# Edge biases seeded into the accumulation banks by ScalarE, and transpositions in another chain's bank

## The chip, the cores and the metric

The kernel runs on all 8 cores of one Trainium2 chip. Each core takes 16 of the 128 graphs (a graph is 128 nodes by 128 features) and holds all weights; the cores exchange nothing. The metric is the device time of the slowest core, in microseconds.

## The reference, cut to what matters

Four residual layers follow one another, each on `h = relu(layernorm(x))`. The change touches the first:

```
h    = max(layernorm(x), 0)
origin = where(adj <= 0, adj, 1)
msg_in  = (einsum('mn,bnd->bmd', origin * adj,   h) + edge_bias)     * sigmoid(h @ gate_weight + bias_gate)
msg_out = (einsum('mn,bnd->bmd', origin.T * adj, h) + out_edge_bias) * sigmoid(h @ out_gate_weight + out_bias_gate)
msg_loop = h * sigmoid(h @ loop_gate)
x = x + relu(msg_in + msg_out + msg_loop)
```

Then come a graph convolution with three masks of `adj` (`z` and `sem` below), two plain graph convolutions followed by LSTMs over windows of 1, 2, 3 and 4 nodes, and an attention layer.

## The kernel before, in words

A core's 16 graphs are four **chains** of four graphs (`GB = 4`, `CHAINS = 4`). A chain's tiles are 128x512, and it owns two PSUM banks, `bankA[c]` and `bankB[c]`. In the stage `pair` chains 0 and 1, and 2 and 3, run together as one pair with their four banks.

Work is cut into named steps. `STEPS` lists, by stage and engine, the steps in the order in which one chain runs them; each adds one to the chain's semaphore of that stage and engine, and `after(stage, engine, c, step)` waits for its place in the list. `PLAN` gives each step a start for each chain. `program_order` sorts an engine's steps by these numbers, and the sorted list is the engine's program: the numbers only order the instructions. Constants are steps of a stage `const` and sit in the same queues.

The first layer's steps for chain c, in the stage `front`:

- VectorE `st0`, `ag0`, `ve0` (L619, L624, L628, L629): statistics of the input; POOL `rs0` (L510, a power of -0.5, with the constant `half` of L540) and `nb0` (L513); ScalarE `h0`: four ReLUs (L806), one for each graph.
- TensorE `hT` (L922): four transpositions into `bankA[c]`; ScalarE `hT` (L823) copies them to SBUF. TensorE `gates` (L947): three gate columns for each graph into `bankB[c]`. VectorE `gz` (L643) adds the gates' bias, ScalarE `tanh` (L826), VectorE `g` (L648).
- TensorE `in` and `out` (L958, L960): the edge bias comes into the bank by two identity matmuls, with the high and the low part of the bias (`ebH`, `ebL`, made by VectorE at L555 and L558), and the matmul with `a_in` or `a_out` (two passes) adds to it.
- ScalarE `u1` (L819): the incoming message times its gate; VectorE `e` (L654) adds the loop message, `u` (L661) the outgoing one, `x1` (L667) the residual. Then follow `st1` to `h1`, `h1H` (L814), `h1L` (L640) and the z-products (L972), and `sem` (L979, L983).

At the start TensorE runs `warm0`, 8 matmuls on a tile of ones (L930), then `colsum` (L935), which waits for the load of the graph tile (adjacency and edge biases, one DMA), then `warm1`, 13 more. SyncE issues all loads in one order, which the change leaves alone.

In an LSTM step of the stage `pair`, `3.0xig` and `3.0xfo` are the input products of window 3, step 0, gates i and g, and o (f and o in later steps; L1016, L1018, L1024); `3.1rig`, `3.2rfo` and so on are the recurrent ones (L1030). ScalarE reads the gates at L846. `3.1xig` writes the banks of i and g again and so waits for ScalarE's `3.0g`.

## Time and profile before

| | |
|---|---|
| median of 3 runs (lowest, highest) | 161.53 us (160.56, 162.1) |
| profiled execution, its own time | 160.52 us |
| span of its slowest core (core 3); of all cores | 158.6 us; 155.8 to 158.6 |
| busy, share of the span: TensorE, VectorE, ScalarE, POOL | 94%, 78%, 75%, 18% |
| chain that ended last: PE, ACT, DVE | 60%, 18%, 13% |
| matmul records; ScalarE; VectorE instructions | 929; 321; 429 |

The span runs from a core's first to its last instruction; the time also holds what lies around it. PE is TensorE's matmuls, PEld its weight loads, DVE VectorE, ACT ScalarE, POOL GpSimd, SPq the DMA-issuing queue of SyncE. A record's duration includes its pipeline: the next instruction of the queue can start before it ends. Tile names in the rows are those of the program, where one tile has several names the first (`e` stands for hT, `u` for u1, `z` for several LSTM tiles).

### The profile page before, as it was taken

The numbers are of one execution on the slowest core, as the hardware profiler recorded it, in microseconds if no ns is written. First come the engines' busy times: TensorE is split into PE (matmuls) and PEld (weight loads), VectorE is DVE, ScalarE is ACT, GpSimd is POOL, SyncE is SP. The second block draws the span as 40 slices with busy tenths as digits, with TensorE's granted clock in tenths as the row PEclk, the third lists the DMA queues.
The fourth block names the chain that finished last, engine by engine and source line by source line (L and its number), as shares of the span: only waits on it lengthen the run. The fifth ranks groups of instructions, "written<-read, shape, count | busy, mean of one in ns | idle before, by whom it ended". The sixth has DMA issues, their size and how long they took to land.

```text
span 158.6 us, 2871 instructions; the slowest of 8 cores (155.8 to 158.6 us)
## 1 busy us (share of the span) xinstructions
PE 148.5 (94%) x929; PEld 123.5 (78%) x929; DVE 123.3 (78%) x429; ACT 119.7 (75%) x321; POOL 29.1 (18%) x52
## 2 busy tenths in 40 slices
PE   3898999999999999999999999999999999899991
PEld 1345666689899998888999987779899988767770
DVE  3573799979948454869958889699697998997894
ACT  3126779998596738899968677666869999999990
POOL 2430264140730863000000000000000030323000
PEclk9999999999999999999999999999999999999998
DMA  4789800000000000000000000000000000000025
GB/s 86 180 192 200 308 17 0 0 6 0 0 6 0 0 0 4 0 0 0 0 4 0 0 2 0 0 4 0 2 0 4 0 2 0 4 0 2 26 75 165
DMA packets 7183, 5.12 MB, mean 32 GB/s; under 512 B 768, under 2 KB 6144, under 8 KB 7168
## 3 DMA queue, kind: packets, MB, share of 16 engines
q1 hardware_dynamic: 7168, 4.94, 12.1%
q8 instruction: 7, 0.11, 0.3%
q14 instruction: 8, 0.07, 0.1%
HBM read 3.89 MB, written 1.05 MB: 31 GB/s over the span
## 4 chain that ended last, share of the span: by engine, by line
PE 60%; ACT 18%; DVE 13%; DMA 3%; POOL 2%; issue 2%; SPq 1%; DVEq 0%; POOLq 0%
PE bank L1030 14%; ACT h L806 8%; PE bank L1024 8%; PE bank L1016 8%; PE bank L1018 8%; PE bank L983 3%; DMA graph_t<-in_graph 3%; PE bank L930 3%; PE bank L991 2%; PE bank L1010 2%; DVE xin L779 2%; PE bank L1005 2%; ACT u L819 2%; PE bank L972 2%; ACT z L846 2%
## 5 line engine op out<-in xcount | busy, mean ns | idle before, releaser
L846 ACT ACTIVATE z<-bank,gb 128x128 f32<-128x128 f32 (+3 forms) x102 | 42.1, 463 | 9.5 <-PE bank L1030 7.8
L1030 PE MATMUL bank<-e,WhhT 128*128 128x128 f32 (+2 forms) x160 | 29.9, 333 | 0.6 <-DVE e L720 0.6
L510 POOL TENSOR_TENSOR rs<-ve,half 128x4 f32<-128x4 f32 x16 | 17.3, 1078 | 50.2 <-DVE ve L629 45.2
L1030 PEld LDWEIGHTS bank<-e,WhhT 128*128 128x128 f32 x160 | 23.1, 191 | 4.2 <-DVE e L720 1.2
L1016 PE MATMUL bank<-hH,WihH 128*128 128x256 f32 (+2 forms) x72 | 22.2, 326 | 0.0
L806 ACT ACTIVATE h<-x,nb,rs 128x128 f32<-128x128 f32 x48 | 20.1, 490 | 2.1 <-POOL nb L513 2.1
L1018 PE MATMUL bank<-hH,WihL 128*128 128x256 f32 (+2 forms) x72 | 20.5, 300 | 0.0
L1024 PE MATMUL bank<-hL,WihH 128*128 128x256 f32 (+2 forms) x72 | 17.1, 300 | 0.0
L1018 PEld LDWEIGHTS bank<-hH,WihL 128*128 128x128 f32 x72 | 13.6, 189 | 0.6
L1016 PEld LDWEIGHTS bank<-hH,WihH 128*128 128x128 f32 x72 | 13.6, 189 | 0.6
L1024 PEld LDWEIGHTS bank<-hL,WihH 128*128 128x128 f32 x72 | 11.6, 188 | 0.7 <-DVE hL L737 0.2
L522 POOL MEMSET wh<- 128x4 f32 x4 | 0.4, 105 | 63.8 <-DVE e L703 63.8
L983 PEld LDWEIGHTS bank<-mats,z 128*128 128x128 f32 x96 | 11.3, 192 | 0.2
L983 PE MATMUL bank<-mats,z 128*128 128x128 f32 x96 | 11.4, 275 | 0.0
L806 ACT ACTIVATE h<-xin,nb,rs 128x128 f32<-128x128 f32 x16 | 6.6, 491 | 5.9 <-POOL nb L513 5.9
L619 DVE BATCH_NORM_STATS2 st<-x 128x6 f32<-128x128 f32 x48 | 10.4, 279 | 0.2
L930 PE MATMUL bank<-warm 128*128 128x512 bf16 x21 | 8.2, 567 | 2.5 <-DVE warm L538 2.5
L695 DVE SCALAR_TENSOR_TENSOR wh<-z 128x128 f32<-128x128 f32 (+2 forms) x20 | 7.2, 359 | 4.0 <-ACT z L846 4.0
L846 ACT ACTIVATE e<-bank,gb 128x128 f32<-128x128 f32 (+2 forms) x20 | 8.5, 425 | 1.0 <-PE bank L1030 0.9
L720 DVE SCALAR_TENSOR_TENSOR u<-z,tc 128x512 f32<-128x512 f32 (+3 forms) x14 | 7.2, 515 | 2.1 <-ACT tc L854 1.5
L830 ACT ACTIVATE z<-bank 128x384 f32<-128x384 f32 x16 | 7.5, 487 | 0.8 <-PE bank L972 0.7
L695 DVE SCALAR_TENSOR_TENSOR e<-z 128x512 f32<-128x512 f32 (+3 forms) x14 | 6.5, 469 | 2.1 <-ACT z L846 2.1
(143 smaller groups left out, 340.1 us busy)
## 6 DMA issues: line engine op xcount, KB each, us to landing
...
```

What stands on the lines that cost most here:

```text
L510: g.tensor_tensor(rs[c][:, :], ve[c][:, 0, :], half[:, :], ALU.pow).then_inc(done, 1)
L619: ins = v.bn_stats(st[c][:, b, :], src[c][:, b, :])
L695: v.scalar_tensor_tensor(out=(ig_ if s else cc)[:, 0:n], in0=ti_[:, 0:n], scalar=1.0, in1=tg_[:, 0:n], op0=ALU.add, op1=ALU.mult).then_inc ...
L806: ins = a(dst[c][:, b, :], src[c][:, b, :], ACT.Relu, bias=nb[c][:, b:b + 1], scale=rs[c][:, b:b + 1])
L830: a(z[c][:, b, :, :], (bankA, bankB)[b % 2][c][:, 0:3 * P].rearrange("p (k n) -> p k n", k=3), ACT.Copy).then_inc(done, 1)
L846: return a(dst, src, ACT.Tanh, bias=gb[:, p - 1, which:which + 1], scale=(1.0 if which == G else 0.5) * (1.0 if p == 1 else 0.5))
L930: ins = mm_(bankB[-1][:, :], warm[:, 0:P], warm[:, :], start=True, stop=True)
L983: ins = mm_(bankA[c][:, b * P:(b + 1) * P], z[c][:, b, k, :], semW[:, k, :], start=False, stop=k == 2, skip_group_check=True)
L1016: mm_(dst, high[:, which * P:(which + 1) * P], xH, start=which in opens, stop=False, skip_group_check=True)
L1018: ins = mm_(dst, low[:, which * P:(which + 1) * P], xH, start=False, stop=False, skip_group_check=True)
L1024: ins = mm_(dst, high[:, which * P:(which + 1) * P], xL, start=False, stop=closes, skip_group_check=True)
L1030: ins = mm_(dst, weights[:, which * P:(which + 1) * P], x_, start=False, stop=True, skip_group_check=True)
```

## The change

For chains 0 and 1 the incoming edge bias, and for all four chains the outgoing one, are copied by ScalarE straight into the bank (`inb0`, `inb1`, `outb`), and the matmul with `a_in` or `a_out` adds to what lies there. Chains 2 and 3 keep the two identity matmuls for `in`. `warm0` now writes all eight banks once, and starts with `warm` as VectorE's first step. The transpositions and the gates of a chain go to `bankT[c]`, the `bankA` of chain 2, 3, 0 or 1, so `bankA[c]` and `bankB[c]` can hold their biases; chains 2 and 3 wait for that bank to be free. `in` stands ahead of `gates`. The first two graphs of chain 0 are normalised by steps of their own (`fst`, `fag`, `fve`, `frs`, `fnb`, `fh0`). `ebH` and `ebL` are half as wide. All of `PLAN` has new numbers, so the order differs on every engine; no operation behind the front is added or removed.

```diff
 STEPS = {
     "const": {
         "pe": ["warm0", "colsum", "warm1"],
-        "act": ["semH", "W1H", "Wg0H", "W2H"],
-        "dve": ["identr", "warm", "half", "ebH", "out0", "in0", "colsum", "rsL", "out1", "ebL", "in1", "a_in",
-                "a_out", "W4H", "biasH", "gb", "bgH", "biasL", "bgL", "gbO", "W3H", "gbIF", "w2", "w2r", "w2b", "w1",
-                "w1r", "maskr"],
-        "pool": ["ones", "zero", "ident", "dg", "sem0", "sem1", "semL", "Wg0L", "W4L", "W1L", "W2L", "W3L"],
+        "act": ["inb0", "inb1", "fh0", "Wg0H", "semH", "W1H", "W2H"],
+        "dve": ["warm", "fst", "fag", "identr", "ebH", "out0", "out1", "in0", "fve", "colsum", "half", "rsL", "ebL",
+                "in1", "a_out", "a_in", "biasH", "biasL", "W4H", "gb", "gbIF", "bgH", "bgL", "W3H", "gbO", "w2",
+                "w2r", "w1", "w1r", "w2b", "maskr"],
+        "pool": ["zero", "ident", "ones", "frs", "fnb", "sem0", "dg", "sem1", "semL", "Wg0L", "W1L", "W3L", "W4L",
+                 "W2L"],
     },
     "front": {
-        "pe": ["hT", "gates", "in", "out", "z0", "z1", "z2", "z3", "sem"],
-        "act": ["h0", "hT", "tanh", "u1", "h1", "h1H", "z0", "z1", "z2", "z3", "h2"],
+        "pe": ["hT", "in", "gates", "out", "z0", "z1", "z2", "z3", "sem"],
+        "act": ["outb", "h0", "hT", "tanh", "u1", "h1", "h1H", "z0", "z1", "z2", "z3", "h2"],
         "dve": ["st0", "ag0", "ve0", "gz", "g", "e", "u", "x1", "st1", "ag1", "ve1", "h1L", "x2", "st2", "ag2", "ve2"],
         "pool": ["rs0", "nb0", "rs1", "nb1", "rs2", "nb2"],
     },
...
 PLAN = {
     "pe": {
         "const": {
-            "warm0": (2390,), "colsum": (6400,), "warm1": (6822,),
+            "warm0": (1370,), "colsum": (6400,), "warm1": (6822,),
...
-            "hT": (9731, 13517, 17723, 22407), "gates": (11305, 15511, 19959, 24171),
-            "in": (12193, 16399, 20847, 25059), "out": (13957, 18163, 22847, 26383),
+            "hT": (10216, 14133, 18219, 22848), "in": (11648, 14573, 18659, 24144),
+            "gates": (12582, 16286, 20839, 25468), "out": (15429, 19983, 23288, 26356),
...
-            "3.0xig": (86363, 97010), "3.0xfo": (87288, 99315), "3.1xig": (88608, 99778), "3.1xfo": (89533, 100703),
-            "3.1rig": (90459, 101698), "3.1rfo": (91582, 102822), "3.2xig": (93562, 105341),
-            "3.2xfo": (94815, 106266), "3.2rig": (95883, 107191), "3.2rfo": (98191, 108315),
+            "3.0xig": (86717, 98328), "3.0xfo": (88498, 99253), "3.1xig": (88962, 100573), "3.1xfo": (89887, 101499),
+            "3.1rig": (90813, 102424), "3.1rfo": (91936, 103547), "3.2xig": (93916, 105913),
+            "3.2xfo": (94841, 106838), "3.2rig": (96080, 107763), "3.2rfo": (97204, 108887),
...
-            "semH": (19724,), "W1H": (22380,), "Wg0H": (35571,), "W2H": (48817,),
+            "inb0": (6400,), "inb1": (7996,), "fh0": (9205,), "Wg0H": (18091,), "semH": (22613,), "W1H": (37262,),
+            "W2H": (50807,),
...
-            "h0": (7512, 11411, 15627, 20621), "hT": (10573, 14779, 19227, 23049),
-            "tanh": (13049, 17309, 22272, 26273), "u1": (13719, 18167, 23546, 30738),
+            "outb": (6932, 7464, 15900, 20530), "h0": (10417, 12347, 17451, 22081),
+            "hT": (11850, 15403, 20032, 23490), "tanh": (13898, 17984, 23043, 30269),
+            "u1": (14343, 18973, 23988, 31214), "h1": (25047, 27265, 32273, 41515),
...
+            "warm": (750,), "fst": (3760,), "fag": (5597,), "identr": (5729,), "ebH": (6400,), "out0": (6536,),
+            "out1": (6790,), "in0": (6994,), "fve": (7131,), "colsum": (7419,), "half": (7707,), "rsL": (7824,),
+            "ebL": (8028,), "in1": (9009,), "a_out": (9477,), "a_in": (9681,), "biasH": (10660,), "biasL": (12848,),
+            "W4H": (31095,), "gb": (34602,), "gbIF": (39520,), "bgH": (39785,), "bgL": (42478,), "W3H": (45692,),
...
+            "zero": (750,), "ident": (988,), "ones": (1394,), "frs": (7915,), "fnb": (8959,), "sem0": (10339,),
...
-        ebH, ebL = sb("ebH", [2, P], F32R), sb("ebL", [2, P], F32R)
+        ebH, ebL = sb("ebH", [P], F32R), sb("ebL", [P], F32R)
...
+        OTHER = (2, 3, 0, 1)
+        bankT = [bankA[k] for k in OTHER]
...
+        FIRST = range(0, 2)
+        def graphs_of(tag, c):
+            return range(2, GB) if (tag, c) == ("0", 0) else range(GB)
...
+            def scale(c, graphs):
+                of = span_of(graphs)
+                return g.tensor_tensor(rs[c][:, of], ve[c][:, 0, of], half[:, of], ALU.pow)
+            def shift(c, graphs):
+                of = span_of(graphs)
+                return g.tensor_tensor(nb[c][:, of], ve[c][:, 1, of], rs[c][:, of], ALU.mult)
...
+                if step == "frs":
+                    pool.wait_ge(*after_const("dve", "half", "fve"))
+                    scale(0, FIRST).then_inc(done, 1)
+                if step == "fnb":
+                    pool.wait_ge(*after_const("pool", "frs"))
+                    shift(0, FIRST).then_inc(done, 1)
...
-                    v.tensor_copy(ebH[:, :, :], edge_biases).then_inc(done, 1)
+                    v.tensor_copy(ebH[:, :], edge_biases[:, 0, :]).then_inc(done, 1)
                 if step == "ebL":
                     dve.wait_ge(*after_const("dve", "ebH"))
-                    v.tensor_tensor(ebL[:, :, :], edge_biases, ebH[:, :, :], ALU.subtract).then_inc(done, 1)
+                    v.tensor_tensor(ebL[:, :], edge_biases[:, 0, :], ebH[:, :], ALU.subtract).then_inc(done, 1)
...
+                if step == "fh0":
+                    act.wait_ge(*after_const("pool", "fnb"))
+                    normed_relus(h, xin, 0, FIRST).then_inc(done, 1)
+                elif step in ("inb0", "inb1"):
+                    act.wait_ge(loaded["graph"], 16)
+                    act.wait_ge(*after_const("pe", "warm0"))
+                    a(as_b(bankA[int(step[3])]), over_b(edge_biases[:, 0, :]), ACT.Copy).then_inc(done, 1)
+                elif step == "semH":
                     act.wait_ge(*after_const("pool", "dg", "sem0", "sem1"))
                     a(a_semH[:, :, :], a_sem[:, :, :], ACT.Copy).then_inc(done, 1)
...
+                if step == "outb":
+                    act.wait_ge(loaded["graph"], 16)
+                    act.wait_ge(*after_const("pe", "warm0"))
+                    a(as_b(bankB[c]), over_b(edge_biases[:, 1, :]), ACT.Copy).then_inc(done, 1)
                 if step in ("h0", "h1", "h2"):
-                    normed_relu(h, (xin, x1, x2)[int(step[1])], "front", c, step[1], done)
+                    normed_relu(h, (xin, x1, x2)[int(step[1])], "front", c, step[1], done,
+                                graphs_of(step[1], c))
...
-                    a(flat(hT[c]), bankA[c][:, :], ACT.Copy).then_inc(done, 1)
+                    a(flat(hT[c]), bankT[c][:, :], ACT.Copy).then_inc(done, 1)
...
+                touched = bankA[0:2] + bankB + bankA[2:4]
                 if step in WARM:
                     pe.wait_ge(*after_const("dve", "warm"))
                     for _ in range(WARM[step]):
-                        ins = mm_(bankB[-1][:, :], warm[:, 0:P], warm[:, :], start=True, stop=True)
+                        ins = mm_(touched[_][:, :] if step == "warm0" else bankA[2][:, :], warm[:, 0:P], warm[:, :], start=True, stop=True)
                     ins.then_inc(done, 1)
                 if step == "colsum":
                     pe.wait_ge(*after_const("pool", "ones"))
...
                     pe.wait_ge(*after_const("dve", "rsL"))
+                    if c == 0:
+                        pe.wait_ge(*after_const("act", "fh0"))
+                        transposes(bankT[c], h[c], FIRST)
                     pe.wait_ge(*after("front", "act", c, "h0"))
-                    transposes(bankA[c], h[c]).then_inc(done, 1)
+                    if c >= 2:
+                        pe.wait_ge(*after("front", "act", OTHER[c], "u1"))
+                    transposes(bankT[c], h[c], graphs_of("0", c)).then_inc(done, 1)
                 if step == "gates":
                     pe.wait_ge(loaded["gate"], 16)
                     pe.wait_ge(*after("front", "act", c, "hT"))
                     for b in range(GB):
-                        ins = mm_(bankB[c][:, 3 * b:3 * b + 3], hT[c][:, b, :], gvec, start=True, stop=True)
-                    ins.then_inc(done, 1)
+                        ins = mm_(bankT[c][:, 3 * b:3 * b + 3], hT[c][:, b, :], gvec, start=True, stop=True)
+                    ins.then_inc(done, 1)
+                if step == "in":
+                    if c < 2:
+                        pe.wait_ge(*after_const("act", f"inb{c}"))
+                    else:
+                        pe.wait_ge(*after_const("dve", "identr", "ebL"))
+                        pe.wait_ge(*after("front", "dve", OTHER[c], "gz"))
+                        for t in (ebH, ebL):
+                            mm_(as_b(bankA[c]), identr[:, :], over_b(t[:, :]), start=t is ebH, stop=False,
+                                skip_group_check=True)
+                if step == "out":
+                    pe.wait_ge(*after("front", "act", c, "outb"))
                 if step in ("in", "out"):
                     dst, w = {"in": (bankA, a_in), "out": (bankB, a_out)}[step]
-                    pe.wait_ge(*after_const("dve", "identr", "ebL"))
-                    if step == "in":
-                        pe.wait_ge(*after("front", "act", c, "hT"))
-                    else:
-                        pe.wait_ge(*after("front", "dve", c, "gz"))
-
-                    for t in (ebH, ebL):
-                        mm_(as_b(dst[c]), identr[:, :], over_b(t[:, step == "out", :]), start=t is ebH, stop=False)
+                    if c == 0:
+                        pe.wait_ge(*after_const("act", "fh0"))
+                    pe.wait_ge(*after("front", "act", c, "h0"))
                     pe.wait_ge(*after_const("dve", "a_" + step))
-                    mm_(dst[c][:, :], w[:, :], flat(h[c]), start=False, stop=True).then_inc(done, 1)
+                    mm_(dst[c][:, :], w[:, :], flat(h[c]), start=False, stop=True, skip_group_check=True
+                        ).then_inc(done, 1)
...
                     pe.wait_ge(*after("front", "act", c, "h1H"))
+                    if b == 0 and c < 2:
+                        pe.wait_ge(*after("front", "dve", OTHER[c], "gz"))
```

## Rows read from the trace of the kernel before

**Rows 1.** Busy time by stretch of core 3: us, then each engine's busy us (records)

```profile
11.85:30.00 18.15, 16.76 (x82) 10.91 (x80) 14.59 (x76) 14.70 (x42) 6.35 (x9) 1.00 0.41 115
...
44.00:122.00 78.00, 77.84 (x512) 70.18 (x511) 58.57 (x137) 59.49 (x142) 8.55 (x10) 1.00 0.01 1
122.00:158.60 36.60, 31.45 (x224) 26.36 (x222) 31.23 (x124) 30.93 (x105) 5.32 (x12) 0.98 0.10 30
```

**Rows 2.** Spans by core

```profile
core 3: 158.6 us, clock 0.996
...
core 7: 157.4 us, clock 0.995
```

**Rows 3.** Timeline of TensorE's start, core 3, then 7: start, us, operation

```profile
2.53 3.59 PE L930 MATMUL bank<-warm 128*128 128x512 bf16 x8 [2.53 <-DVE warm L538]
6.70 0.77 PE L935 MATMUL bank<-graph_t,ones 128*128 128x128 f32 x2 [0.58 <-DMA graph_t<-in_graph]
7.26 4.59 PE L930 MATMUL bank<-warm 128*128 128x512 bf16 x13
11.69 0.60 PE L922 MATMUL bank<-ident,h 128*128 128x128 f32 x4
...
7.29 0.46 PE L935 MATMUL bank<-graph_t,ones 128*128 128x128 f32 x2 [1.30 <-DMA graph_t<-in_graph]
7.59 2.97 PE L930 MATMUL bank<-warm 128*128 128x512 bf16 x13
10.39 0.60 PE L922 MATMUL bank<-ident,h 128*128 128x128 f32 x4
```

**Rows 4.** Chain of waits and timeline around chain 0's messages, core 3

```profile
13.07 1.02 PE bank L947 x8
14.09 0.57 PE bank L958 x2
14.66 0.88 PE bank L960 x2
...
14.59 0.17 DVE L648 TENSOR_SCALAR gg<-gt 128x12 f32<-128x12 f32 x1 [0.29 <-ACT gt L826]
15.56 1.14 ACT L819 ACTIVATE u<-bank,gg 128x128 f32<-128x128 f32 x4 [1.00 <-PE bank L960]
16.83 1.14 DVE L654 SCALAR_TENSOR_TENSOR u<-h,gg,u 128x128 f32<-128x128 f32 x4 [1.30 <-ACT u L819]
```

**Rows 5.** Timeline of ScalarE, core 3

```profile
7.38 1.65 ACT L806 ACTIVATE h<-xin,nb,rs 128x128 f32<-128x128 f32 x4 [5.30 <-POOL nb L513]
...
28.47 0.62 ACT L814 ACTIVATE hH<-h 128x512 fp32r<-128x512 f32 x1
28.99 1.64 ACT L806 ACTIVATE h<-x,nb,rs 128x128 f32<-128x128 f32 x4
```

**Rows 6.** Timeline of POOL, core 3

```profile
6.05 1.02 POOL L510 TENSOR_TENSOR rs<-ve,half 128x4 f32<-128x4 f32 x1 [4.38 <-DVE half L540]
7.15 0.20 POOL L513 TENSOR_TENSOR nb<-ve,rs 128x4 f32<-128x4 f32 x1
...
32.33 1.42 POOL L510 TENSOR_TENSOR rs<-ve,half 128x4 f32<-128x4 f32 x1 [3.77 <-DVE ve L629]
```

**Rows 7.** Timeline of VectorE in the front, core 3

```profile
25.95 0.41 DVE L536 CAST WihH<-WihT 128x512 fp32r<-128x512 f32 x1
...
28.01 0.22 DVE L572 CAST bias_r<-rows_bc 128x128 fp32r<-128x128 f32 x1
...
29.26 0.68 DVE L640 TENSOR_TENSOR hL<-h,hH 128x512 fp32r<-128x512 f32 x1
```

**Rows 8.** Timeline of TensorE and ScalarE around the second pair's first products, core 3

```profile
101.02 1.29 PE L1030 MATMUL bank<-e,WhhT 128*128 128x336 f32 x4
101.22 0.97 ACT L846 ACTIVATE z<-bank,gb 128x336 f32<-128x336 f32 x2 [0.29 <-PE bank L1024]
101.90 0.57 PE L1016 MATMUL bank<-x3H,WihH 128*128 128x336 f32 x1
```

121 lines of the change are left out of this document (72 added, 49 removed), and 151 rows, old and new, of the table PLAN.

## Prediction, made before the changed kernel was run

> **What bounds the kernel now.** I read the span by core first, then the busy time by stretch, then the start of two cores, then the chain of waits. The slowest core spans 158.6 us [rows 2]. From 44 to 122 us TensorE is busy in 77.84 of 78.00 us, and VectorE and ScalarE in about 59 each [rows 1], so in the middle only TensorE's own work and its gaps count. Before 30 us it is busy in 16.76 of 18.15 us while VectorE and ScalarE have some 14.6 each: three engines with little slack, tied in chains. In the last 36.6 us no engine is full.
>
> The start decides which core is slowest. The first transposition of chain 0 starts at 10.39 us on core 7 and 11.69 on core 3 [rows 3]; subtracted from their spans, 157.4 and 158.6 [rows 2], this leaves 147.0 and 146.9 us. What is lost or won ahead of that transposition shows up whole at the end. Core 3 is late because its 13 warming matmuls take 4.59 us where core 7 takes 2.97 for the same 13 [rows 3]. That is up to about 0.43 us for 512 columns (the 1.2 GHz level) against 0.215 (2.4 GHz).
>
> **The change, part by part.**
>
> *TensorE loses matmuls.* Each pair of identity matmuls costs 0.57 us on the chain [rows 4]. There are eight pairs before (two for each of four chains) and two after: 6 × 0.57 = 3.4 us less. This would be the gain if TensorE alone bounded the front. It is instead the best end of this term, since the partial sums feed ScalarE and VectorE.
>
> *ScalarE gains six copies of 128x512.* No row shows one with PSUM as its destination. The nearest is the 128x512 copy from SBUF to SBUF, 0.62 us, after which the next instruction starts 0.52 us later [rows 5]. So 0.5 to 0.62 us each, 3.0 to 3.7 us in all; I take 0.52, as a queue is full here. Four stand ahead of chain 0's normalisation, in time where ScalarE sat idle 5.30 us [rows 5], and there they cost nothing as long as the normalisation comes later for another reason (next). Two stand in front of h0 of chains 2 and 3, inside the busy stretch. The page "ScalarE: Activation LUTs" of the Trainium skill (section "Step-by-step: what each stage is for") calls PSUM the lower-latency destination for ScalarE; by it the copies would lie at or under the 0.52, and six times a tenth less would move the sum by 0.3 us at most.
>
> *Chain 0 starts later.* Before, `half` and `ve0` come ahead of everything that waits for the graph, so the pow on POOL starts at 6.05 and h0 at 7.38 [rows 5, 6]. After, `fve`, `ve0` and `half` stand behind `ebH`, which waits for the graph, and the scales of chain 0 are made in two halves. On core 3 the graph releases TensorE at 6.70 [rows 3]. From there: some seven short VectorE instructions, at 0.2 each 1.4 us (a 128x128 cast takes 0.22 [rows 7]), to 8.0; two rounds of pow and product on POOL, each 1.10 from pow to product and 0.20 for the product [rows 6], to 10.6; half of the 1.65 us of four ReLUs [rows 5], to 11.5. Core 3's warming ends at 11.85 anyhow, so it loses nothing. On core 7, whose graph is 0.6 later (7.29 against 6.70), the same sum gives 12.1. Two of the four transpositions are done by then (half of 0.60 us), so it stands as if it had started at 11.8, where it started at 10.39: 1.4 us lost.
>
> In POOL's rows the pow took 1.02 us at 6.05 and 1.42 at 32.33 [rows 6]. I take 1.02 and keep 0.4 for each round as the upper bound. "SBUF — State Buffer" of the Trainium skill (section "Who interferes with whom") says that a VectorE instruction with two SBUF inputs contends with a GpSimd one that reads SBUF. By it the two rounds, now beside VectorE's graph work, would be the long kind and the sum would be 0.8 higher; no row here tells which instruction stood in the way of the long pow.
>
> *`in` goes ahead of `gates`.* Before, TensorE idles from the transpositions' end (11.69 + 0.60) to 13.07, waiting for ScalarE's copy [rows 4], then runs gates, and `in` last, and the scaling u1 on ScalarE waits 1.00 us for it [rows 4]. After, `in` (0.88 us) needs no copy and fills the gap. u1 then waits for the gate value, written by VectorE from 14.59 for 0.17 us [rows 4]: it starts at 14.8 in place of 15.56, and `e`, the VectorE step behind it, at 16.1 in place of 16.83: 0.75 us gained. On core 7 the same 0.75 comes off the 1.4 lost: +0.65.
>
> *VectorE's front stretch.* From `e` of chain 0 to `h1L` of chain 0 (16.83 to 29.26) it hardly stops. Two constants leave the stretch: W4H, at most 0.41, and biasH, at most 0.22 [rows 7]. Of these 0.6 us I take 0.2: after them u1 of chain 2, which stands on ScalarE behind a bias copy, is what `e` waits for. So TensorE gets its first z-products 0.95 us earlier on core 3. Bounds of the front as a whole: a gain of 3.4 (all matmul time comes through) to a loss of 1.0 (both inner copies, 2 × 0.52, fall on the chain).
>
> *Later order.* Behind the front no operation differs, only the order. One change is plain: the second pair's `3.0xig` now comes behind `3.2rfo` of the first. Before, the first pair's four recurrent matmuls (1.29 us, at 101.02) and the 0.57 us of `3.0xfo` cover ScalarE's two gate reads (0.97 us from 101.22), for which `3.1xig` waits [rows 8]. After, `3.0xfo` alone covers them: they end 1.17 us behind `3.0xig`, of which 0.57 is covered, so 0.6 us of idle TensorE in a stretch where TensorE is everything. Bounds 0 (had they been read early) and 1.2. All other exchanges (z-products against w-products, the last stage's ScalarE queue) I cost at nothing, covered by TensorE's full queue; without cover each is one matmul group, 0.5 to 1 us either way, and this term keeps both ends.
>
> **The sum.** Core 3: 158.6 - 0.95 + 0.6 = 158.3. Core 7: 157.4 + 0.65 - 0.2 + 0.6 = 158.45, now the slowest. The profiled execution took 160.52 us, 1.9 around its span, and would take 160.4; it lies 1.0 under the median of the three runs shown, 161.53. I forecast a median of **161.4 us, no change**.
>
> **Rivals.**
>
> *TensorE's time comes through* (27 in 100). For it: 16.76 of 18.15 us busy in the front [rows 1] and full afterwards. Against it: VectorE has no lighter load, and two copies come onto the busy ScalarE. With the full 3.4 us and the 0.6 of the pair still lost: 161.5 - 2.8 = 158.7 us.
>
> *The long pause at the start* (20 in 100; slower). warm0 now waits for a memset that comes first, and ends about 1.2 us sooner than at 2.53 + 3.59 [rows 3], while colsum still waits for the graph; TensorE's pause grows from 0.6 to 1.8 us on core 3. If it then stays at the lower level through warm1, on the core with the latest graph 13 × 0.43 = 5.6 us begin at 7.59, transpositions start at 13.2 instead of 11.69, and the first transpositions and `in` cost double (0.60 + 0.88 more): +3.0, less 0.95, plus 0.6, on 161.5: 164.1 us. It decides from the point where warm1 ends behind 12.1, where h0 is ready. Against it: core 7 paused 1.30 us before colsum and yet ran warm1 in 2.97 [rows 3].
>
> *No change* holds 53: the sum with its small bounds lies from 160.0 to 163.0. The faster rival's price is its full amount, and part of its cases lie short of it, so a range that reaches down to 158.7 leaves out some 8 in 100 there; reaching up to 163.4 takes in the small overshoots of the slower one (both rounds of POOL at the long duration, one more group uncovered) and leaves out some 12. What can be told from no change is 1%, 1.6 us. Faster by over 1%: 0.27; within: 0.53; slower: 0.20.
>
> **What the profile after would show.** Right: one pair of identity matmuls in each of chains 2 and 3 only; ScalarE copies of about 0.6 us from the graph on; h0 of chain 0 in two halves with the last ReLU near 11.5 on core 3's kind of core; first transpositions of all cores within 1 us, none before 11; `e` of chain 0 at 16.1, `h1L` at 28.3; an idle TensorE of 0.6 us behind the second `3.0xfo`. Wrong: TensorE with almost no gap from 14 to 30 us and z-products from 27 (the faster rival); first transpositions behind 12.5 with warm1 above 5 us (the slower one); copies of ScalarE above 0.8 us; or a last stage that is longer or shorter by over 1 us at the same entry, which I have put at nothing.

## The result, and the profile after

The changed kernel takes 163.47 us (median of 4 runs, 163.12 to 164.01); the kernel before, run beside it, 161.48. The ratio is 1.0148, 95% interval [1.0116, 1.018]: slower by 1.5%, where the forecast was no change at 161.4 us and the range ended at 163.4. Medians, here and below, are over all runs of a kernel; ratios, their intervals and mean spans leave out its slow runs (one die held at a lower clock, or over 1.5% above the fastest): 2 of 11 of `e3_fill_gaps`, 1 of 11 of `f4_warm11_fill`, 1 of 12 each of `g1_best` and `g4_before_warm0_early`, and 5 of 12 of `g2_norm_first`.

The page of the changed kernel, header, TensorE's busy time and the granted clock in 40 slices of 4 us:

```profile
span 161.4 us, 2869 instructions; the slowest of 8 cores (159.6 to 161.4 us)
...
PE 147.1 (91%) x917; PEld 122.6 (76%) x917; DVE 122.3 (76%) x431; ACT 122.2 (76%) x327; POOL 30.4 (19%) x54
...
PEclk9959996999999999999999999999999999999999
```

TensorE worked 91% of the span, where it was 94%. In the clock row of the kernel before every slice but the last is a 9; here the third (8 to 12 us) is a 5, and the seventh (24 to 28 us) a 6: one lies in the start, the other in the middle of the front. The spans by core, with the mean granted clock:

```profile
core 3: 161.4 us, clock 0.979
...
core 5: 160.9 us, clock 0.997
```

Core 3 grew from 158.6 us [rows 2] to 161.4 at a lower clock, core 5 to 160.9 at nearly full clock. So there is more than one cause, and I look for each where it lies. The start of TensorE, core 3 and then core 5 (start, busy us, operation, idle time before it and what ended it; answers to [rows 3]):

```profile
1.52 3.49 PE L1001 MATMUL bank<-warm 128*128 128x512 bf16 x8 [1.52 <-DVE warm L610]
7.34 0.46 PE L1006 MATMUL bank<-graph_t,ones 128*128 128x128 f32 x2 [2.33 <-DMA graph_t<-in_graph]
7.63 4.66 PE L1001 MATMUL bank<-warm 128*128 128x512 bf16 x13
12.13 0.60 PE L991 MATMUL bank<-ident,h 128*128 128x128 f32 x4
...
7.80 0.77 PE L1006 MATMUL bank<-graph_t,ones 128*128 128x128 f32 x2 [2.68 <-DMA graph_t<-in_graph]
8.36 5.33 PE L1001 MATMUL bank<-warm 128*128 128x512 bf16 x13
13.52 0.60 PE L991 MATMUL bank<-ident,h 128*128 128x128 f32 x4
```

On core 5 TensorE paused 2.68 us ahead of `colsum`, the 13 matmuls of `warm1` took 5.33 us, and the first transposition started at 13.52. (The clock row of core 5 reads 1.00 from 8 to 12 us all the same; for the start I go by the matmuls' own time, 5.33 us against 2.97 for the same 13 on core 4.) The eight cores start it at 9.5 to 13.5 us (mean 11.9), where those of the kernel before start it at 9.0 to 11.7 (mean 10.1).

From that transposition to the first z-product cores 5, 6 and 7 take 16.7 to 16.8 us, the kernel before 17.8 on most cores: the gain of about 1 us in the front is there. Cores 0 to 4 take 17.5 to 20.2. TensorE of core 3 in that stretch:

```profile
17.22 0.95 PE L1023 MATMUL bank<-gate_t,e 128*128 128x3 f32 x8
19.21 0.63 PE L991 MATMUL bank<-ident,h 128*128 128x128 f32 x4 [1.04 <-ACT h L846]
19.59 0.47 PE L1032 MATMUL bank<-ebH,identr 128*128 128x512 f32 x1
...
22.95 1.02 PE L1023 MATMUL bank<-gate_t,e 128*128 128x3 f32 x8 [0.94 <-ACT e L892]
25.09 0.95 PE L991 MATMUL bank<-ident,h 128*128 128x128 f32 x4 [1.12 <-ACT h L846]
25.84 1.92 PE L1042 MATMUL bank<-h,a_out 128*128 128x512 f32 x2
26.76 1.42 PE L1032 MATMUL bank<-ebH,identr 128*128 128x512 f32 x1
27.98 0.63 PE L1032 MATMUL bank<-ebL,identr 128*128 128x512 f32 x1
```

Three times it waits about 1 us for ScalarE (h0 of chain 2, the gate operand, h0 of chain 3). Behind the third wait the matmuls run at the lower level: two of `out` take 1.92 us (1.02 at 20.99), the one of `ebH` 1.42 (0.47 at 19.59). The granted clock of such stretches (us, busy us by engine with records, then clock, DMA share, GB/s), core 3 and then core 5:

```profile
20.00:24.00 4.00, 3.03 (x14) 1.63 (x12) 3.96 (x21) 2.92 (x10) 1.58 (x2) 1.00 0.23 80
24.00:28.00 4.00, 2.91 (x8) 1.81 (x9) 3.60 (x21) 3.31 (x12) 1.91 (x3) 0.66 0.01 2
...
24.00:28.00 4.00, 2.89 (x13) 1.83 (x13) 3.91 (x25) 3.63 (x13) 1.61 (x3) 1.00 0.00 2
```

0.66 on core 3 and 1.00 on core 5. A mean of 0.66 is a stretch partly at 1.2 and partly at 2.4 GHz. Cores 0 to 4 have such a dip, cores 5 to 7 have none. The kernel before shows none between 20 and 30 us on any core; its core 6 has one earlier (0.57 from 12 to 16 us).

There is a second difference on core 3. Its page puts a load on the chain that ended last, the one of chain 3's input, which lands at 19.06 us (DMA had 3% in the kernel before, the graph's load). The chain holds 11.97 us of this load, from 7.09 on. First the page's line, then VectorE, which waits for it:

```profile
PE 60%; DVE 14%; ACT 9%; DMA 7%; SPq 4%; POOL 2%; issue 2%; DVEq 0%; POOLq 0%; ACTq 0%
...
19.09 0.49 DVE L565 BATCH_NORM_STATS2 st<-xin 128x6 f32<-128x128 f32 x2 [1.00 <-DMA xin<-in_x]
```

`u` of chain 0 stands behind these statistics in VectorE's queue, and TensorE's wait of 0.94 us at 22.95 follows from it; cores 0, 2 and 5 to 7 have no such wait. So the cores sort themselves: 16.8 us from the first transposition to the first z-product with neither a dip nor a wait for this load (5 to 7), 17.5 and 17.7 with a dip (2 and 0), 18.6 with a dip and this load 1.00 us late (3), 20.2 with a dip and the load 1.85 us late (4). On core 1 two other inputs are late, by 0.85 and 1.02 us, and it takes 19.4.

ScalarE on core 3 [rows 5 has the kernel before]:

```profile
5.10 1.28 ACT L862 ACT_TABLE_LOAD   x1 [5.10 <-PE bank L1001]
7.23 0.60 ACT L862 ACTIVATE bank<-graph_t 128x512 f32<-128x512 f32 x1 [0.84 <-DMA graph_t<-in_graph]
7.76 1.10 ACT L877 ACTIVATE bank<-graph_t 128x512 f32<-128x512 f32 x2
...
9.75 0.88 ACT L846 ACTIVATE h<-xin,nb,rs 128x128 f32<-128x128 f32 x2 [0.37 <-POOL nb L498]
10.81 0.88 ACT L846 ACTIVATE h<-xin,nb,rs 128x128 f32<-128x128 f32 x2 [0.18 <-POOL nb L498]
...
15.30 1.14 ACT L888 ACTIVATE u<-bank,gg 128x128 f32<-128x128 f32 x4 [0.30 <-DVE gg L702]
...
22.67 0.63 ACT L877 ACTIVATE bank<-graph_t 128x512 f32<-128x512 f32 x1
23.19 1.66 ACT L846 ACTIVATE h<-xin,nb,rs 128x128 f32<-128x128 f32 x4
```

A copy into the bank takes 0.60 to 0.63 us, the next instruction starts 0.52 to 0.53 later. The four early copies stand between the graph and h0, the one at 22.67 directly ahead of the h0 that TensorE waits for until 25.09. The load of the activation table (1.28 us at 5.10) ends ahead of the graph and costs nothing.

**Behind the front** no operation differs, yet this part grew. I measured from the start of the first z-product to the start of the last output step (x plus attention, VectorE), on each core. It is 126.4 to 126.5 us on all eight cores of the kernel before, whenever the z-products start, and 128.0 to 128.1 on seven cores of the changed one (127.4 on core 7). In the stretch from 44 to 122 us TensorE is now idle for 0.90 us, where it was 0.16 [rows 1]:

```profile
44.00:122.00 78.00, 77.10 (x504) 69.80 (x503) 59.28 (x143) 58.57 (x140) 9.16 (x12) 1.00 0.01 1
```

0.60 of it stands at the second pair's first products (timeline of TensorE; compare [rows 8]):

```profile
103.39 0.32 PE L1109 MATMUL bank<-x3L,WihH 128*128 128x336 f32 x1
104.31 0.42 PE L1101 MATMUL bank<-x3H,WihH 128*128 128x336 f32 x1 [0.60 <-ACT z L915]
```

The rest comes at the end. POOL and ScalarE of core 3 around chain 0's last layer norm:

```profile
146.74 0.20 POOL L498 TENSOR_TENSOR nb<-ve,rs 128x4 f32<-128x4 f32 x1
...
147.04 0.64 ACT L972 ACTIVATE wh<-bank 128x258 f32<-128x258 f32 x2
147.70 0.38 ACT L981 ACTIVATE z<-bank 128x256 f32<-128x256 f32 x1
147.98 1.64 ACT L846 ACTIVATE h<-x,nb,rs 128x128 f32<-128x128 f32 x4
```

Its operand `nb` is written by 146.94, but ScalarE first copies the projections and scores of other chains and starts the four ReLUs (L846) at 147.98. In the kernel before they follow the operand at once (core 3, POOL and ScalarE):

```profile
144.83 0.20 POOL L513 TENSOR_TENSOR nb<-ve,rs 128x4 f32<-128x4 f32 x1
...
145.06 1.65 ACT L806 ACTIVATE h<-x,nb,rs 128x128 f32<-128x128 f32 x4
```

The last x3 starts 111.8 us behind the first z-product before and 112.4 after; from there to the last output step it is 14.6 and 15.6.

### The profile page after: what moved, and what is told of

The parts are those of the page before. It is cut to its first block, busy times and chain, and to the rows that moved or that the text cites. A ratio compares the mean times of both kernels' runs of the same rounds, so it can differ in the third digit from the quotient of the medians.

```text
span 161.4 us, 2869 instructions; the slowest of 8 cores (159.6 to 161.4 us)
## 1 busy us (share of the span) xinstructions
PE 147.1 (91%) x917; PEld 122.6 (76%) x917; DVE 122.3 (76%) x431; ACT 122.2 (76%) x327; POOL 30.4 (19%) x54
## 4 chain that ended last, share of the span: by engine, by line
PE 60%; DVE 14%; ACT 9%; DMA 7%; SPq 4%; POOL 2%; issue 2%; DVEq 0%; POOLq 0%; ACTq 0%
PE bank L1115 14%; DMA xin<-in_x 7%; PE bank L1109 7%; PE bank L1101 7%; PE bank L1103 7%; PE bank L1068 3%; ACT h L846 3%; PE bank L991 3%; SPq L463 2%; PE bank L1076 2%; PE bank L1042 2%; PE bank L1095 2%; PE bank L1090 2%; PE bank L1226 2%; DVE xin L833 2%; PE bank L1057 2%
## 5 line engine op out<-in xcount | busy, mean ns | idle before, releaser
L915 ACT ACTIVATE z<-bank,gb 128x128 f32<-128x128 f32 (+3 forms) x102 | 41.9, 464 | 10.2 <-PE bank L1115 7.2
L494 POOL TENSOR_TENSOR rs<-ve,half 128x4 f32<-128x4 f32 (+1 forms) x17 | 17.5, 1032 | 50.3 <-DVE ve L576 42.5
L846 ACT ACTIVATE h<-x,nb,rs 128x128 f32<-128x128 f32 x48 | 19.8, 489 | 1.8 <-POOL nb L498 1.8
L774 DVE SCALAR_TENSOR_TENSOR e<-z,tc 128x128 f32<-128x128 f32 (+2 forms) x20 | 7.2, 359 | 3.9 <-ACT tc L942 1.4
L991 PE MATMUL bank<-ident,h 128*128 128x128 f32 x32 | 6.0, 297 | 3.2 <-ACT h L846 2.5
## 6 DMA issues: line engine op xcount, KB each, us to landing
xin<-in_x SPq DMA_DIRECT2D x8, 128.0 KB, 5.8
out<-xin SPq DMA_DIRECT2D x8, 128.0 KB, 1.9
mats<-in_sem_gcn_w SPq DMA_DIRECT2D x1, 320.0 KB, 10.2
```

Of the source, the lines that this page charges most:

```text
L494: return g.tensor_tensor(rs[c][:, of], ve[c][:, 0, of], half[:, of], ALU.pow)
L774: v.scalar_tensor_tensor(out=dst, in0=a, scalar=1.0, in1=b, op0=ALU.add, op1=ALU.mult).then_inc(done, 1)
L846: ins = a(dst[c][:, b, :], src[c][:, b, :], ACT.Relu, bias=nb[c][:, b:b + 1], scale=rs[c][:, b:b + 1])
L915: return a(dst, src, ACT.Tanh, bias=gb[:, p - 1, which:which + 1], scale=(1.0 if which == G else 0.5) * (1.0 if p == 1 else 0.5))
L991: ins = nc.tensor.transpose(dst[:, b * P:(b + 1) * P], src[:, b, :], ident[:, :])
```

## Theories

Three causes, none excluding the others, and one rival to them:

- **Order**: the order of the steps behind the front costs 1.6 us, wherever the z-products start.
- **Start**: `warm0` begins 1 us earlier and stops 1 us earlier, and the longer pause ahead of the graph leaves `warm1` at the lower level.
- **Clock**: the waits for ScalarE in the front bring the lower level back at 20 to 30 us.
- **Wait** (rival to the last two): statistics of chain 3's input now stand ahead of `u` of chain 0 on VectorE and wait for its load (1.00 us at 19.09 on core 3).

All ratios below are to the kernel before on the same chip, with the 95% interval. "z starts" is the range over the eight cores; "z to end" is the stretch defined above.

## Experiments on the order

**The order of the kernel before, put back from z on** (`f1_order_from_z`). Every step with a start behind 27.7 us, and the late constants, takes the number of the kernel before; the front stays as changed.

```diff
-            "z2": (29443, 34832, 36944, 46720),
+            "z2": (29090, 34451, 39461, 49006),
...
-            "w0": (45784, 54226, 55863, 63157),
+            "w0": (44303, 47182, 57213, 62918),
...
```

> The changed kernel's start and front, and from the first z-product on, in every queue, the order of the kernel before (the late constants too). The earlier swap cut the two orders at the plain graph convolutions, in the middle of an interleaved stretch, and lost 2.6 us from first z-product to last output; this one cuts where the queues agree. ORDER: from the first z-product to the last output 126.5 us in place of 128.0 on every core, and the run takes 163.5 - 1.5 = 162.0 (ratio to before 1.003 to 1.008). Rival FRONT: the stretch stays at 127.5 to 128.0, since chain 3 comes late, and the run at 163.3.

Measured: 160.64 us, ratio 1.0001 [0.9975, 1.0027]; z starts 27.5 to 29.8, z to end 126.5 to 126.7, the clock dip still there on seven cores. The order theory holds: the stretch is back at its old length, and this is the largest of the three. The ratio came out lower than forecast (1.003 to 1.008), since here the z-products also start 1.0 us earlier (28.8 us in the mean of the cores, 29.9 in the profile of the changed kernel), although the front is as it was. I come back to that below.

**Which part of the order?** Five swaps of a piece of it did not fit, and each tells the same. `e1_back_of_before` gives the changed kernel the numbers of the kernel before for the stages gcn to att, but leaves the z-products and late constants in theirs; `e2_before_new_back` is its mirror.

```diff
-            "q": (40942, 47248, 53338, 59978),
+            "q": (40517, 45238, 54736, 61142),
...
```

> The changed kernel with the old order numbers for every step from the plain graph convolutions to the end; loads, constants and the first two layers keep the new order. Theory ORDER: from the first z-product to the last output a core takes 128.0 us in the changed kernel and 126.4 before, on every core, so the order behind the front alone costs 1.6; this run takes 163.5 - 1.6 = 161.9. Rival FRONT: the longer back half is an echo of the late front (a chain that comes late stays late); then the old order gives back under 0.5 and the run takes 163.0 to 163.5.

> The kernel before with the new order numbers for every step from the plain graph convolutions to the end, and nothing else of the change. ORDER: 161.5 + 1.6 = 163.1. FRONT: 161.5 to 162.0.

Measured: 165.05 us, 1.0248 [1.0201, 1.0294], z to end 130.4 to 130.6; and 165.68 us, 1.0287 [1.0242, 1.0333], z to end 130.6 to 131.1. Both expectations missed: each is worse than either whole order (126.4 and 128.0). The loss is made at the seam: the last w2-product, which belongs to the first stage behind the cut, comes 45.4 to 45.7 us behind the first z-product, where it is 41.6 in the one whole order and 42.4 in the other. The two orders interleave the steps there differently.

`f2_att_order` swaps the stage att alone, `g3_pair_swap` only the exchanged pair of input products with what reads it.

```diff
-            "z": (146470, 135662, 142968, 141438),
+            "z": (145363, 135010, 138876, 141635),
...
```

> The changed kernel with the old order numbers for the last stage (attention) alone. TAIL: behind the last chain's residual the changed kernel needs 15.6 us to the last output and the kernel before 14.6; if the order inside the last stage does it, the stretch from the first z-product on is 127.0 and the run takes 162.5. Rival EARLIER: the 1.0 us comes with the last LSTM stage's order (chain 0 ends 0.6 later and meets the others' attention steps on ScalarE); then the tail stays at 15.6, or longer, as old and new order now meet, and the run takes 163.5 to 164.5.

```diff
-            "3.0xig": (86717, 98328),
+            "3.0xig": (86717, 97203),
...
```

> The changed kernel with one exchange undone in the last stage's input products: 3.0xig of the second pair ahead of 3.2rfo of the first pair, as in the kernel before, with the consumers on ScalarE and VectorE in that order. If the pair's idle time (0.60 us on core 3) is part of the 1.6 us behind z: z to the last output step takes 127.4 instead of 128.0 us and the ratio to before is about 1.011 against 1.015. Rival (the last 1.6 us lie in the orders taken together, and one exchange undone misfits as the cut orders did): 128.0 or longer, up to 130, ratio 1.015 to 1.027.

Measured: 165.26 us, 1.0273 [1.0227, 1.0319], z to end 130.5 to 130.6, the time above both of its forecasts (162.5; 163.5 to 164.5); and 163.34 us, 1.0192 [1.015, 1.0234], z to end 128.8 to 129.4. Undoing the one exchange that I had singled out made the kernel slower, as its rival said.

**A cut without a seam** (`h1_tail_of_before`, `h2_before_tail_of_after`). At the start of the stage pair hardly any step stands ahead of the cut in one order and behind it in the other. The stages pair, last and att are swapped whole, one way and the other; `h3_last_att_of_before` swaps last and att only.

```diff
-            "3.0xig": (86717, 98328),
+            "3.0xig": (86363, 97010),
...
-            "z": (146470, 135662, 142968, 141438),
+            "z": (145363, 135010, 138876, 141635),
...
```

> The changed kernel with the order of the kernel before from the input products of the chained pairs to the end (the stages pair, last and att of the written-out order, whole). No instruction of these stages lies ahead of the cut in one kernel and behind it in the other, so nothing misfits at the seam. If the 1.6 us lie behind the start of the pairs (the exchanged pair 0.6, the attention tail 1.0): z to the last output step takes 126.6 to 126.9 us where the changed kernel takes 128.0, and the ratio to the kernel before is 1.003 to 1.007. Rival (the loss is made ahead of the pairs, at w2, where the last w2 is 0.8 us late, and only carried): 127.8 to 128.1 and ratio 1.012 to 1.016. If it misfits all the same: over 129.

> The mirror of the last kernel: the kernel before with the changed kernel's order in the stages pair, last and att. If the loss lies there: z to the last output step takes 127.8 to 128.0 us instead of 126.4, ratio 1.008 to 1.010 with the front and the start untouched. Rival (loss ahead of the pairs): 126.4 to 126.6, ratio 0.999 to 1.002.

> The changed kernel with the order of the kernel before in the stages last and att alone; the exchanged pair of input products stays as the changed kernel has it. If pair (0.6 us) and tail (1.0 us) are two terms: z to the last output step takes 127.2 to 127.4 us, ratio 1.008 to 1.011, and the 0.6 us of idle TensorE at the second pair's input products is still there. Rival (one term, in the tail): 126.6 to 126.9, as with all three stages.

Measured: `h1` 161.49 us, 1.0058 [1.0022, 1.0095], z to end 126.9 to 127.3; `h2` 162.35 us, 1.0097 [1.0062, 1.0132], z to end 128.3 to 128.4, on every core, with the front and the start of the kernel before. `h3` 162.93 us, 1.0117 [1.0084, 1.0151], z to end 128.5 to 128.8, where I had expected 127.2 to 127.4: a misfit again. So the order from the pairs on costs 1.9 us where it is put behind the kernel before, and 0.8 to 1.1 of the 1.6 us go when it is taken out of the changed one; the other 0.8 stands ahead of the pairs, where the last w2-product comes 42.4 instead of 41.6 us behind the first z-product. With the 1.9 of `h2` this would make 2.7 and not 1.6, so the two are no separate prices. `h2` on core 3 shows both places of the changed kernel again (TensorE, then POOL and ScalarE):

```profile
101.78 0.42 PE L1158 MATMUL bank<-x3H,WihH 128*128 128x336 f32 x1 [0.59 <-ACT z L988]
...
144.19 0.20 POOL L655 TENSOR_TENSOR nb<-ve,rs 128x4 f32<-128x4 f32 x1
...
145.43 1.64 ACT L948 ACTIVATE h<-x,nb,rs 128x128 f32<-128x128 f32 x4
```

The same 0.6 us of idle TensorE, and the last ReLUs 1.04 us behind their operand. `h1` has neither the pair's exchange nor its idle time, and its last x3 still starts 112.3 to 112.6 us behind the first z-product, as in the changed kernel (112.4 to 112.5): so the pair's 0.6 us of idle TensorE does not show there.

**Which queue holds the tail** (`i1_last_relu_first`, `i2_and_scores_behind`). `i1` moves chain 0's last ReLUs on ScalarE ahead of the copies; `i2` also puts chain 2's score matmuls on TensorE behind chain 0's projections.

```diff
-            "h301": (143234, 130507, 134532, 138202), "h323": (144009, 131282, 136388, 138977),
+            "h301": (142100, 130507, 134532, 138202), "h323": (142110, 131282, 136388, 138977),
```

> The changed kernel with the last ReLUs of chain 0 on ScalarE ahead of the two wh copies and the transposed scores' copy of other chains that stand before them in the attention tail. On core 3 they start at 147.98 us though their last operand is written by 146.94. If ScalarE's queue alone makes the tail 1.0 us longer: they start 0.9 to 1.0 us earlier and z to the last output step takes 127.0 to 127.2 us instead of 128.0. Rival (TensorE's queue holds the chain too: two score matmuls and a mask matmul of chain 2 stand in front of chain 0's transpositions, until 148.74): the ReLUs start earlier, z to the end 127.8 to 128.1.

> The last kernel, and on TensorE the score matmuls of chain 2 behind chain 0's projections, with their consumer on VectorE one place later. If both queues together hold the last chain: z to the last output step takes 127.0 to 127.4 us. Rival (chain 2's own chain then ends last, as its scores come 2.5 us later): 127.8 or more.

Measured, one run each: 163.05 us with z to end 129.0 to 129.1, and 165.34 us with 130.2 to 131.9 (the kernel before 160.94). Both longer than 128.0. In `i1` the ReLUs do start 1 us earlier, but then TensorE waits for the scores' copy that they overtook (core 3):

```profile
147.03 0.71 PE L1388 MATMUL bank<-wh,z 128*128 128x130 f32 x4 [0.88 <-ACT z L1129]
```

So ScalarE's queue is not alone in holding the tail, and the tail's 1.0 us has no single instruction to its name.

## Experiments on the start and the clock

**Fill the waits** (`e3_fill_gaps`). Five more matmuls on the tile of ones ahead of the transpositions of chains 2 and 3, into a bank that the transpositions then overwrite.

```diff
-                    pe.wait_ge(*after("front", "act", c, "h0"))
                     if c >= 2:
                         pe.wait_ge(*after("front", "act", OTHER[c], "u1"))
+                        for _ in range(5):
+                            mm_(bankT[c][:, :], warm[:, 0:P], warm[:, :], start=True, stop=True)
+                    pe.wait_ge(*after("front", "act", c, "h0"))
```

> The changed kernel with five more 128x512 bf16 matmuls (0.22 us each at 2.4 GHz, 1.1 in all) on the tile of ones ahead of the transpositions of chains 2 and 3, in the gaps of about 1 us in which TensorE waits for ScalarE's h0; they write the bank that the transpositions overwrite. CLOCK: five of eight cores of the changed kernel show a granted clock of 0.58 to 0.67 in a stretch of 4 us between 20 and 28 us, behind such gaps, which costs about 1 us there; filled, no core shows it and the run takes 162.5 to 163.0. Rival WAIT: the cores without a dip end no earlier, as VectorE and late input bound the front; then 163.5, or up to 0.3 more for the added matmuls.

Measured: 162.2 us, 1.0059 [1.0024, 1.0093], z starts 27.3 to 29.1 (30.5 on core 6, the only one with a dip), z to end 128.0 on six cores (127.4 and 128.2 on the others). On core 3:

```profile
21.50 1.24 PE L1166 MATMUL bank<-warm 128*128 128x512 bf16 x5
...
23.05 1.02 PE L1192 MATMUL bank<-h,a_out 128*128 128x512 f32 x2
23.51 0.80 PE L1182 MATMUL bank<-ebH,identr 128*128 128x512 f32 x1
```

Two matmuls of `out` in 1.02 us again, where they took 1.92. Clock holds: TensorE does more work and the kernel is faster for it, 1.0059 where the changed kernel stands at 1.0148 (each against the kernel before on its own chip; the intervals do not meet).

**Take the load's wait away** (`e4_stats_late`): the statistics of chain 3's input behind `u` of chain 0.

```diff
-            "st0": (4960, 8233, 11160, 16576), "ag0": (5465, 9213, 13052, 17469),
+            "st0": (4960, 8233, 11160, 17740), "ag0": (5465, 9213, 13052, 18780),
```

> The changed kernel with the statistics of chain 3's input (st0 and ag0) moved behind the step u of chain 0 in VectorE's queue. WAIT: VectorE stands at them for the last input load, 1.00 us on core 3 and 1.85 on core 4, ahead of u of chain 0; moved, u starts 1 us earlier and the run takes 162.5 to 163.0. CLOCK: the start of chain 3 is later by about 1 us, the gap of TensorE longer, the dip stays, and the run takes 163.3 to 164.0.

Measured: 163.29 us, 1.0135 [1.0089, 1.018], z starts 29.0 to 31.5, a dip on all eight cores. The forecast of Wait did not come. But the edit moves the wait rather than removing it: the normalisation of chain 3 now comes later, TensorE waits for it up to 1.47 us (1.12 before), and from the first transposition to the first z-product no core takes less than 18.4 us. So this run does not clear the late load, which stands on core 3's chain. What can be said is by cores of the changed kernel, as above: some 0.7 to 0.9 us for the dip, and about 1 us more on core 3 for the load. The load's share stays argued from rows; no run takes it away alone.

**Lengthen the first warm group** (`f3_warm11`), so that it ends where it ended before, and both cures together (`f4_warm11_fill`).

```diff
-WARM = {"warm0": 8, "warm1": 13}
+WARM = {"warm0": 11, "warm1": 13}
...
```

> The changed kernel with 11 warming matmuls ahead of the graph's arrival in place of 8, so that TensorE's pause before colsum shrinks from 1.0 to 2.7 us to about 0. START: warm1 takes more than 4 us in 19 of 32 core records with the new start and in 3 of 16 with the old one, and the pause is the cause: with 11 it is over 4 us in a fifth of the cores at most, the latest first transposition comes near 11.5 in place of 12 to 13.5, and the run takes 162.8 to 163.3, the dip at 20 to 28 us staying. Rival: it makes no difference, as h0 of chain 0 comes at 11 to 12 us anyhow; 163.5.

> Both: 11 warming matmuls, and five more ahead of the transpositions of chains 2 and 3. START and CLOCK add up: 162.2 (fill alone) less 0.3 to 0.6, 161.6 to 161.9, with first z-products between 27 and 28.5 us on all cores; the 128.0 us from there to the end stay. Rival: the filled kernel is bound by late input loads on its slowest core, and 162.2 stays.

Measured: 161.78 us, 1.0083 [1.0047, 1.0119], and 161.53 us, 1.0059 [1.0024, 1.0094]. `warm1` takes at most 3.19 us on all 16 cores of the two, the first transposition starts by 10.9. `f3` gained more than forecast (162.8 to 163.3), and its dip did not stay on every core: four of eight have none, without any filler. And the two cures do not add up: `f4` has the ratio of the fillers alone, 1.0059. In `f4` no core shows a dip at 20 to 30 us and z starts at 27.3 to 28.3, about where it starts in the kernel before (mean 28.1). What is left of the loss is z to end, 127.4 to 128.0, against 126.4 to 126.5.

**The cause put into the kernel before** (`g4_before_warm0_early`): only the tile of ones is written first.

```diff
-        "dve": ["identr", "warm", "half", "ebH", "out0", "in0", "colsum", "rsL", "out1", "ebL", "in1", "a_in",
+        "dve": ["warm", "identr", "half", "ebH", "out0", "in0", "colsum", "rsL", "out1", "ebL", "in1", "a_in",
...
-            "identr": (1634,), "warm": (1770,), "half": (5994,), "ebH": (6400,), "out0": (7796,), "in0": (7987,),
+            "identr": (1634,), "warm": (700,), "half": (5994,), "ebH": (6400,), "out0": (7796,), "in0": (7987,),
```

> The kernel before, with only the warm tile's memset ahead of the identity on VectorE, so that the first warm group starts about 1 us earlier and TensorE pauses that much longer before the graph arrives. If the longer pause is what keeps the second warm group at the lower level: that group takes over 4 us on at least half of the cores (3 of 16 core records of the kernel before do), hT starts up to 2 us later there, and the run is 0.3 to 1.2 us longer (ratio 1.002 to 1.008). Rival (the late start of the new kernel comes from the moved table load or the bias memsets): the second group takes 3 us as before, ratio 0.998 to 1.002.

Measured: 161.54 us, 1.0048 [1.0011, 1.0085]. `warm1` takes 4.1 to 5.6 us on four of the eight cores; on core 5:

```profile
1.53 3.60 PE L930 MATMUL bank<-warm 128*128 128x512 bf16 x8 [1.53 <-DVE warm L538]
7.10 0.77 PE L935 MATMUL bank<-graph_t,ones 128*128 128x128 f32 x2 [1.98 <-DMA graph_t<-in_graph]
7.66 5.55 PE L930 MATMUL bank<-warm 128*128 128x512 bf16 x13
```

Start holds as well, put into the kernel before by itself. Over all profiles, `warm1` took more than 4 us on 54 of 96 cores where `warm0` started at 1.5 with eight matmuls, on 5 of 24 where it started at 2.5, and on none of 32 with eleven matmuls. On a single core the length of the pause does not decide: `warm1` took 5.22 us behind a pause of 0.68 (`f2_att_order`, core 0) and 2.97 behind one of 2.00 (changed kernel, core 1). The page "TensorE: Matmul & The Clock Gate" of the Trainium skill (Part 1, on the HAM clock gate) says that the number of slow matmuls at a kernel's start differs from run to run of one kernel; the cores of one execution differ likewise here, 2.97 to 5.52 us for the same 13 matmuls.

## Experiments on a version meant to beat both

`g1_best` has the order of `f1_order_from_z`, the eleven matmuls and the fillers. `g2_norm_first` adds chain 0's normalisation ahead of the edge-bias constants on VectorE, and the first ReLUs ahead of the copies on ScalarE.

```diff
-            "fh0": (9205,),
+            "fh0": (6300,),
...
-            "fve": (7131,),
+            "fve": (5740,),
...
-            "half": (7707,),
+            "half": (5760,),
...
```

> The changed kernel with the order of the kernel before from the z-products on, 11 matmuls in the first warm group and five filler matmuls ahead of the transpositions of chains 2 and 3. If order, start and clock are separate terms that add: the second warm group takes at most 3.2 us, no core shows a lowered clock between 20 and 30 us, z starts at 27.3 to 28.3 us on each core, z to the last output step takes 126.5 us, and the ratio to the kernel before is 0.990 to 0.996. Rival (each gain hides the next: the input loads of the last stages set their own time): z to the end stretches by what the front gave, ratio 0.998 to 1.002.

> g1_best with the degree normalisation of both graphs ahead of the bias constants on VectorE, and the first feature halves ahead of the bias copies on ScalarE. If ScalarE's h0 is what opens the recurrence on every core: e of chain 0 comes 0.5 to 1.0 us earlier than in g1_best and z starts at 26.6 to 27.6 us, ratio 0.003 to 0.006 below that of g1_best. Rival (the matmul queue of the front, not h0, sets the start of z): h0 earlier, z where it was, same ratio within 0.002; in that case TensorE shows the earlier time as a gap.

Measured: `g1` 160.2 us, 0.9986 [0.9954, 1.0018], z starts 27.6 to 28.3 but 30.2 on core 4 (granted clock 0.57 from 12 to 20 us there), z to end 126.6 to 126.8; `g2` 161.52 us, 1.0019 [0.9976, 1.0062]. In `g2` the first transposition starts at 9.1 to 10.3 instead of 10.2 to 10.9, but z at 27.0 to 28.8: no earlier. The ratio that I expected of `g1`, 0.990 to 0.996, missed: its parts are in place, but with them the z-products start where they start in the kernel before, so nothing is won. `g2` went as its rival has it: the z-products start no earlier, and TensorE idles for 1.0 to 1.5 us near 11 us on five cores. Neither beats the kernel before by an amount that can be told.

The mean span of the eight cores, over the runs that the comparisons use, separates the parts better than the slowest core does (the kernel before on the same chip subtracted):

| kernel | mean core, us | ratio |
|---|---|---|
| order undone (`f1`) | 158.02 - 157.27 = +0.75 | 1.0001 |
| clock filled (`e3`) | 158.92 - 157.61 = +1.31 | 1.0059 |
| start lengthened (`f3`) | 159.13 - 157.27 = +1.86 | 1.0083 |
| start and clock (`f4`) | 158.63 - 157.27 = +1.36 | 1.0059 |
| all three (`g1`) | 157.48 - 157.30 = +0.18 | 0.9986 |
| only the early `warm0`, on before (`g4`) | 157.77 - 157.30 = +0.47 | 1.0048 |
| only the new tail, on before (`h2`) | 159.19 - 157.34 = +1.85 | 1.0097 |

The changed kernel itself stands at 160.12 us, and the kernel before at 157.27 to 157.61 on four chips: +2.5 to +2.9. Undoing the order takes 1.8 to 2.1 of it, start and clock together 1.1 to 1.5. Together that is 0.6 to 0.9 more than `g1` got back. Most of this overlap seems to lie in the 160.12 itself. Six other kernels, on four chips, have the changed front and start (`e1`, `f1`, `f2`, `g3`, `h1`, `h3`); their mean spans, each less what its stretch from z to the end is longer or shorter than the changed kernel's, give 159.3 to 159.5 us. Against 159.4, an estimate, the order is worth 1.4, start and clock together 0.8, and `g1` got back 1.9: an overlap of 0.2 to 0.3.

## Why the prediction was wrong, by its steps

- **Two steps failed.** On core 3 I had written 158.6 - 0.95 + 0.6 = 158.3 us, and it spans 161.4.
- **The first is the front**: "So TensorE gets its first z-products 0.95 us earlier on core 3". They came 1.26 us later (30.75 us, before 29.49). The first transposition took 0.44 of the 2.2 us between the two. The rest, 1.8, lies between it and the first z-product: 18.6 us where my step gives 16.85. I had let TensorE's freed time be a possible gain and its idle time cost nothing. Instead there were three gaps of about 1 us, and behind the third the lower level for some 3 us. By the cores of the same execution the dip accounts for 0.7 to 0.9 of the 1.8 (17.5 to 17.7 us against 16.8). The remaining 1 us goes with the load of chain 3's input, for which I had no term at all: I had read VectorE's stretch as one that "hardly stops". The fillers (`e3`) show the dip's part by experiment; the load's part is read from rows only.
- **The second is the order**: "All other exchanges (z-products against w-products, the last stage's ScalarE queue) I cost at nothing, covered by TensorE's full queue". The stretch from the first z-product to the last output step grew by 1.6 us, by the same amount on seven cores (0.9 on core 7). The pair was in the sum at 0.6; the term that I put at nothing is the other 1.0 us, and some 0.8 of the whole is already there at the last w2-product. The two ends that I gave it (0.5 to 1 us either way for each group) would have covered it; the value did not.
- *The pair.* Its rows came out to the hundredth: 0.60 us of idle TensorE. But that idle time is no price that can be taken back alone: with the pair restored the stretch became longer, 128.8 to 129.4 us instead of 128.0 (`g3`).
- *ScalarE's copies.* 0.60 us and 0.52 to the next, as taken. The rule that I had cited from the page "ScalarE: Activation LUTs" of the Trainium skill (section "Step-by-step: what each stage is for"), PSUM as the lower-latency destination, agrees in sign and is worth 0.02 us each: 0.60 against 0.62 from SBUF to SBUF. That it is the destination which does it is not shown, as ScalarE's 128x512 copies out of the bank into SBUF take 0.59 to 0.61 too.
- *Chain 0 starts later.* I had h0 done at 11.5 on core 3; it ended at 10.81 + 0.88 = 11.69. The pow on two columns took 0.71 and 0.70 us instead of 1.02, and the graph came at 7.34 instead of 6.70. Two mis-sized terms that cancelled; that the end came within 0.2 us is luck.
- *The long pow.* I left open what made it long. Now a product `nb` took 0.75 us at 142.02 where its like takes 0.20, beside a VectorE product of two SBUF inputs (0.68 us from 142.04):

```profile
142.02 0.75 POOL L498 TENSOR_TENSOR nb<-ve,rs 128x4 f32<-128x4 f32 x1
...
142.04 0.68 DVE L815 SCALAR_TENSOR_TENSOR z<-z 128x512 f32<-128x512 f32 x1
```

  The product ends at 142.77, just behind VectorE's 142.72. On the chain of core 3 this cost 0.48 us (ScalarE's idle time ahead of 142.81); the two products `nb` of the kernel before behind 138 us took 0.20. The page "SBUF — State Buffer" of the Trainium skill (section "Who interferes with whom") says that a VectorE instruction with two SBUF inputs contends with a GpSimd instruction that reads SBUF. These two rows agree with it; no run takes the VectorE instruction away to show it.
- *`in` ahead of `gates`.* u1 starts at 15.30 on core 3, 0.5 later than the 14.8 that I had written, mostly because the first transposition is 0.44 later there. Forecast: from the transpositions to `e` 0.75 us less. It is 4.4 us where it was 5.1 (core 3: 12.13 to 16.56, before 11.69 to 16.83). Right, and the whole front on the three cores without a dip and without that wait is 1.0 us shorter, as forecast (0.95).
- *What the profile after would show.* I wrote that all first transpositions would lie within 1 us and none before 11; they lie from 9.5 to 13.5. Both halves of that miss come from `warm1`: 2.97 us on core 4, 5.33 to 5.52 on cores 5 to 7.
- *The long pause.* I gave it 20 in 100 and argued against it from core 7, which had paused 1.30 us and run `warm1` in 2.97. One core was thin evidence: after the change the pauses are 1.0 to 2.7 us and six of eight cores ran `warm1` in 4.3 to 5.5. Its price, hT at 13.2, is what cores 5 to 7 show (13.0 to 13.5). It is one of the causes, and not the one that made core 3 the slowest.
- *The time.* The result, 163.47 us, lies near the "long pause" rival's 164.1, but for another sum. On core 3, behind the forecast 158.3: 0.4 of a later first transposition, 0.7 to 0.9 of the dip, about 1 with the late load, 1.0 of the order.
